# Row statistics of the first edge stage, computed two trips ahead and in front of the tensor product inputs

## The diff under test

On VectorE the statistics of a trip (`norm_stats`) are moved from the start of the trip before it, where they stood ahead of the products, to the end of the trip two before it, in front of the tensor product inputs. On GpSimd their powers (`inv_norms`) go behind the gathers and scatters, for the trip after next. On ScalarE the squares go in front of the exponentials and the copies of the second transposes.

```diff
@@ gpsimd
                 if l == 0:
                     inv_norms(Trip(0, 0))
+                    inv_norms(Trip(0, 1))
                 def edge_trip(tr):
-                    if l == 0 and tr.has(1, ETRIPS):
-                        inv_norms(tr.shift(1))
                     if tr.has(ahead, ETRIPS):
                         gathers(tr.shift(ahead))
                     if tr.has(-1, ETRIPS):
                         scatters(tr.shift(-1))
+                    if l == 0 and tr.has(2, ETRIPS):
+                        inv_norms(tr.shift(2))
@@ scalar
                         norm_and_messages(tr.shift(1))
                         radial_out(tr.shift(1))
+                    if tr.has(2, ETRIPS):
+                        squares(tr.shift(2))
                     ac.wait_ge(S["d_ready"], cnt(ph, "d_ready", tr))
                     ac.activation(pc[:, :, :], dd[:, :, :], ACT.Exp).then_inc(S["exp_done"], 1)
                     inputs_t(tr)
-                    if tr.has(2, ETRIPS):
-                        squares(tr.shift(2))
@@ vector
                     norm_stats(Trip(0, 0))
                     norm_rows(Trip(0, 0))
+                    norm_stats(Trip(0, 1))
                     inputs(Trip(0, 0))
                     def edge_trip(tr):
-                        if tr.has(1, ETRIPS):
-                            norm_stats(tr.shift(1))
                         products(tr)
                         if tr.has(1, ETRIPS):
                             norm_rows(tr.shift(1))
                         if tr.has(-1, ETRIPS):
                             attention(tr.shift(-1))
                         first_outputs(tr)
+                        if tr.has(2, ETRIPS):
+                            norm_stats(tr.shift(2))
                         if tr.has(1, ETRIPS):
                             inputs(tr.shift(1))
```

## The program it belongs to

```python
mu = jnp.mean(s, axis=-1, keepdims=True)
var = jnp.var(s, axis=-1, keepdims=True)
s_n = (s - mu) * jax.lax.rsqrt(var + EPS) * gamma_s + beta_s
rms = jnp.sqrt(jnp.mean(jnp.sum(v * v, axis=-1), axis=-1, keepdims=True) + EPS)
v_n = v / rms[..., None] * gamma_v[None, :, None]
...
msg_s = (s_n @ Ws_src)[src] + (s_n @ Ws_dst)[dst]
msg_v = jnp.einsum('ncx,cd->ndx', v_n, Wv_src)[src] + jnp.einsum('ncx,cd->ndx', v_n, Wv_dst)[dst]
w1 = rbf @ W_rbf
m1_s, m1_v = _cg_tp(msg_s, msg_v, y0, y1, w1[:, :CS], ...)   # products of message, edge attributes, radial weights
a = jnp.sum(leaky(m1_s @ W_alpha) * alpha_dot, axis=-1)       # attention, softmax over the edges of a node
val_s, val_v = gated(m1_s @ Ws_val, m1_v @ Wv_val)
m2_s, m2_v = _cg_tp(val_s, val_v, y0, y1, w2_ss, ...)         # second tensor product
agg = jax.ops.segment_sum(alpha * h(m2_s, m2_v), dst, num_segments=n)
```

## Baseline

| what | value |
|---|---|
| median of 3 runs | 5783.19 us (5777.97 to 5790.87) |
| the profiled execution, its span | 5781.43 us, 5779.6 us |
| busy share of the span: PE, DVE, ACT, POOL | 70%, 71%, 43%, 69% |
| stretch 420 to 1500 us, inside the first edge stage (1080 us): PE, DVE, ACT, POOL busy | 915.1, 923.3, 380.6, 781.5 us |
| granted TensorE clock there | 0.78 |
| one trip there (L1655 on DVE starts at 1000.40 and again at 1028.44) | 28.04 us |

### Profiler output for the unedited kernel

One profiled execution on the slowest core, in us unless ns is written; L12 is line 12 of the kernel. 1 busy time (PEld: TensorE's weight loads), 2 busy tenths in 40 slices (PEclk: granted clock), 3 DMA queues, 4 the chain that ended last, 5 costly groups with the idle time before them and its releaser, 6 DMA issues.

```text
span 5779.6 us, 96082 instructions
## 1 busy us (share of the span) xinstructions
PE 4073.7 (70%) x19079; PEld 3130.0 (54%) x19079; DVE 4085.8 (71%) x12820; ACT 2488.5 (43%) x5292; POOL 3973.4 (69%) x4703
## 2 busy tenths in 40 slices
PE   2688888888846667776555577775555799976665
PEld 1466666666645545444555544444555455546655
DVE  2588888888869964544988845454666566658998
ACT  0233333333325543332666633333777444434555
POOL 2577777777624468886666678886888777766666
PEclk9687777777877878887655578887777899986666
DMA  5411111111158842222455422223565322225555
GB/s 182 133 36 35 35 35 35 35 35 36 30 136 232 234 109 53 53 53 72 153 164 164 151 59 55 55 55 106 185 185 185 79 60 62 61 57 179 182 182 164
DMA packets 760876, 594.36 MB, mean 103 GB/s; under 512 B 307759, under 2 KB 643135, under 8 KB 760720
## 3 DMA queue, kind: packets, MB, share of 16 engines
q1 hardware_dynamic: 603152, 449.29, 26.5%
q0 software_dynamic: 157568, 143.55, 10.5%
HBM read 361.87 MB, written 245.17 MB: 105 GB/s over the span
## 4 chain that ended last, share of the span: by engine, by line
DVE 30%; issue 20%; PE 19%; POOL 16%; DMA 6%; ACT 4%; SPq 3%; POOLq 1%; DVEq 1%; ACTq 0%
POOL agg L822 6%; PE ps L1176 5%; DVE nbs L1892 4%; PE ps L1260 3%; POOL G L792 3%; DVE R L1885 3%; DMA agg<-OUT,scid 3%; PE ps L1286 2%; DVE angk L1825 2%; POOL nrs L876 2%; PE ps L1348 2%; DMA es_in<-in_edge_attr 2%; SPq L680 2%; PE ps L1290 1%; DVE R L1878 1%
## 5 line engine op out<-in xcount | busy, mean ns | idle before, releaser
L822 POOL DMA_INDIRECT agg<-OUT,scid x800 | 1045.1, 1306 | 327.2 <-issue 255.6
L1561 DVE TENSOR_TENSOR PR<-ps,WT 128x500 f32<-128x500 f32 (+1 forms) x500 | 329.7, 676 | 710.6 <-PE ps L1348 689.9
L1176 PE MATMUL ps<-ident,X 128*128 128x128 f32 x1176 | 270.6, 373 | 693.2 <-ACT XR L1116 660.8
L1400 PE MATMUL ps<-nwm,WT 128*128 128x128 f32 (+1 forms) x3136 | 678.0, 385 | 5.2 <-DVE R L1875 4.2
L1400 PEld LDWEIGHTS ps<-nwm,WT 128*128 128x128 f32 x3136 | 627.5, 285 | 7.8 <-ACT WT L1107 5.7
L792 POOL DMA_INDIRECT G<-tab_a,gidx x400 | 519.2, 1298 | 136.3 <-issue 128.2
L1286 PE MATMUL ps<-rb,PR 128*125 128x193 f32 (+2 forms) x1600 | 540.4, 425 | 95.0 <-ACT O L1040 43.0
L1176 PEld LDWEIGHTS ps<-ident,X 128*128 128x128 f32 x1176 | 178.1, 188 | 734.7 <-issue 734.6
L792 POOL DMA_INDIRECT Y<-in_x,gidx x300 | 413.8, 1379 | 208.5 <-issue 208.2
L876 POOL TENSOR_TENSOR nrs<-nrs,mhalf 128x4 f32<-128x4 f32 x392 | 420.3, 1072 | 71.8 <-POOL nrs L875 71.8
L1176 PE MATMUL ps<-ident,es_in 125*16 125x125 f32 (+2 forms) x800 | 154.3, 329 | 365.0 <-DMA es_in<-in_edge_attr 359.9
(11 more groups left out here) (257 smaller groups left out, 10720.8 us busy)
## 6 DMA issues: line engine op xcount, KB each, us to landing
X<-tab_a SPq DMA_DIRECT2D x196, 322.0 KB, 3.6
agg<-zeros SPq DMA_DIRECT2D x24, 1568.0 KB, 19.1
AG<-agg SPq DMA_DIRECT2D x98, 384.0 KB, 3.0
tab_a<-Y SPq DMA_DIRECT2D x100, 322.0 KB, 4.0
AG<-agg SPq DMA_DIRECT2D x98, 328.0 KB, 4.4
AG<-agg SPq DMA_DIRECT2D x98, 324.0 KB, 3.4
AG<-agg SPq DMA_DIRECT2D x98, 322.0 KB, 3.3
X<-tab_b SPq DMA_DIRECT2D x98, 322.0 KB, 3.8
```

Of the source, the lines that this page charges most:

```text
L822: gp.indirect_dma_start(agg[:, :], bass.IndirectOffsetOnAxis(ap=scid[b][:, j:j + 1], axis=0), OUT[b][:, j, :], None, bounds_check=AROWS - ...
L1176: return pe.transpose(dst, src, ident[0:parts, 0:parts])
L1400: pe.matmul(NPO[b][:, j // 2, o + 32:o + w], NT[b][:, j * NP:(j + 1) * NP], nwm[l][:, :], start=True, stop=True)
L1561: ve.tensor_tensor(PR[c][0:w, :], psF[0:w, c, 0:EC], wT[tr.b][c][0:w, 0:EC], ALU.mult)\
```

## Forecast, written ahead of the run

VectorE was taken as nearest to a limit; with the change a loop through ScalarE's squares takes 31.7 us a trip against 28.0, 3.7 us more in 50 trips, about 183 us: 5965 us, range 5860 to 6060.

## On the chip

Run time went up by 3.1%.

| what | before | after |
|---|---|---|
| median | 5780.58 us (4 runs, 5775.65 to 5790.87) | 5962.85 us (4 runs, 5949.99 to 5971.96) |
| ratio to before, 95% interval | | 1.0313 (1.0295 to 1.0332) |
| span of the profiled execution | 5779.6 us | 5959.5 us |
| PE, DVE, ACT, POOL busy in the span | 70%, 71%, 43%, 69% | 69%, 69%, 42%, 65% |
| second LK on VectorE of 50, last LK | 214.12, 1602.92 us | 221.57, 1779.90 us |

LK is the first step of the first outputs on VectorE, once in every trip, so its starts count the trips; the table leaves out the first, which holds the start of the stage. The span grew by 179.9 us, and 177.0 us of that lies before the last LK: the other stages kept their time. Busy time hardly changed either (VectorE 4085.8 before, 4100.8 after); the new time is waiting.

A forecast was written before the change was run, and what follows sets the result against it.

The forecast's parts named there:

- two trips ahead: First edge stage: statistics moved this far remove VectorE's wait for GpSimd's powers, 64.3 us in 41 trips, 1.57 us a trip.
- The loop through the squares: Every first-edge-stage trip: inputs wait for statistics, these for ScalarE's squares behind the last weight copy; 31.7 us against 28.0.
- the loop's 31.7 us: Sum per trip: 12.5 us to last weight copy, squares 1.0, sum over them 0.93, inputs 3.9, to second output copy 13.3.
- The prediction's way to a faster kernel: Messages and radial weights at TensorE's full clock: squares some 4 us earlier, time down to about 5670 us; faster 0.08.
- the way from the output copy to the last weight copy: Loop term: end of second copy of first outputs (1022.11) to end of last weight copy (1034.65), 12.5 us.
- From the end of the inputs to the output copy: Loop term: TensorE, ScalarE and the products need 13.3 us (1008.79 to 1022.11) up to the second output copy.
- a lower clock there: Inputs' transposes on TensorE, behind the new idle stretch: a lower clock would cost more; no size given.
- The old trip: First edge stage before the change: 50 trips of 28.0 us, the length the loop was compared with.
- 3.7 us forecast: Added time in each of 50 trips of the first edge stage, about 183 us in all.
- The gain: VectorE's waits for powers (1.57 us a trip) and squares (0.71 us): at most about 2.3 us a trip, 114 us in all.

## Review

### Why the prediction was right, and where its steps were off

The forecast was 5965 us, slower by about 183 us; measured were 5962.85 us against 5780.58 us. The main cause of the slowdown is that VectorE's statistics were put in front of the tensor product inputs. There they cost time twice: they wait for ScalarE's squares, which stand behind the copies of the radial weights, and they no longer cover TensorE's transposes of the inputs. With the squares done ahead of the weight copies and all else as changed, the kernel took 5861.44 us, 101 us less than after the change and 79 us more than before it. So the larger part, 101 of 181 us, is the wait for the squares. The other 79 us come with the statistics' place. In the traces this is lost cover: with the squares early, VectorE's way to the end of the inputs was 2.9 us longer a trip than before, and the way from there to the next trip, which the statistics had left, only 1.1 us shorter.

**What the change really moves.** Read in order, its "two trips ahead" is a swap of neighbours. On VectorE the end of a trip was inputs of the next trip, then statistics of the trip behind that; now it is statistics, then inputs. On GpSimd the order of powers, gathers and scatters is the same list as before with the loop boundary elsewhere. Only the two swaps, on VectorE and ScalarE, act. Moving the squares alone gave 1.0011 times the time before (0.9987 to 1.0035). Moving the statistics (and their powers, in their old order) alone, with the squares left at the end of ScalarE's trip, gave 6188.03 us. So the swap on VectorE is what costs, and the swap on ScalarE makes it cheaper.

**The loop through the squares.** The prediction closed a loop: output copy, messages, weight copies, squares, sum over the squares, inputs, back to the output copy. In the trace after the change it is there: in a long trip the sum over the squares starts 3.89 us late, on the end of the squares, and the inputs behind it stand still although their messages had been copied 7.2 us before. The Trainium skill, Perfetto Trace Analysis, section Tensor Engine Instruction (MATMUL, LD_WEIGHTS), says that VectorE and ScalarE work strictly first in, first out. The trace agrees: nothing of the inputs, from the copy at 1053.98 us on, passed the waiting sum.

**A step that was off: the loop does not close in every trip.** The prediction let each of the 50 trips take the loop's 31.7 us. The trips alternate instead, 30.3 to 30.6 and 34.3 to 34.5 us, once the first few are over. In the short ones TensorE had the full clock (1.00) in the weights, the squares were there in time, and VectorE's own list and TensorE's chain set the length; in the long ones it had 0.50, and the loop set it. The mean, 32.47 us, is near the 31.7 by a balance of long trips above it and short ones below; that the number fits so closely is partly luck. The prediction's way to a faster kernel, the full clock in messages and weights, came true in half of the trips (1.00 from 1006.5 to 1016.5 us, over both of them in one short trip), but those did not even come back to the old mean of 28.93 us. In a short trip VectorE's own list took 16.0 us from the output copy to the end of the inputs, with the statistics now in it, and the chain from there to the next output copy 14.5 us.

**Terms that were mis-sized.** In the long trip that ends at 1072.3 us, the way from the output copy to the last weight copy was 14.0 us instead of 12.5, because the messages ran wholly at half clock. From the end of the inputs to the output copy were 14.4 us instead of 13.3: the transposes of the inputs came behind an idle stretch of TensorE and took 2.76 us at a granted clock of 0.54 for them and what follows. The prediction had read them from this one trip of the kernel before:

```profile
1009.27 1.55 PE L1176 MATMUL ps<-ident,EE 125*128 125x125 f32 x12
```

That trip was the quickest kind. In 400 to 1500 us the same transposes took 1.55 to 2.76 us before, 2.34 us in the mean, and 2.76 us in every trip after the change. The prediction said that a lower clock there would cost more, but gave it no term in the sum. That the idle stretch is what lowered the clock is not shown: with the squares early TensorE stood idle for 0.57 us there, and the transposes had 0.50 all the same. The old trip, too, was taken as 28.0 us from one place; the mean is 28.93. New and old were low by nearly the same (0.8 and 0.9 us), so the difference, 3.7 us forecast and 3.53 measured, came out well; this, too, was luck.

**The gain.** The prediction saw that the wait for GpSimd's powers would go, and it went (64.3 us in 41 trips before, none after). It bought nothing, since new waits behind TensorE took its place: per trip in 400 to 1500 us of the trace, VectorE waited 1.62 us for the transposes of the inputs, 1.53 us for the second outputs and 0.66 us for the first outputs, where before the three were together 0.2 us.

What stays open is how the 79 us divide between the transposes that lie bare and their lower clock; no run held one of them fixed. The run with the squares early gives a hint: where its transposes had a granted clock of 0.78 and took 1.88 us, the trip took 29.2 us, near the old mean of 28.93 us; where they had 0.50 and took 2.76 us, it took 31.1 to 31.4 us.

### What to carry to other kernels

Before moving a step "ahead" in hand-interleaved lists, write both lists out in order: a move by one more trip may be a swap with one neighbour, and then the question is what that neighbour releases. A step that other engines wait for (here the inputs) should not stand behind one that only VectorE needs later, above all when that one waits for something late on another engine. Work with slack is useful where it covers the answer time of another engine; taking it from there lays that time bare, here at 79 us in 50 trips.

### What the runs showed of the hardware

- TensorE's clock and the length of the trips alternated together after the change. With the same instructions in each trip, the radial weights ran at a granted clock of 1.00 in one trip and, with the messages, at 0.50 in the next, and trips of 30.5 and 34.4 us alternated nearly to the end of the stage. With a longer wait in each trip (statistics in front, squares back at the end of ScalarE's trip) nearly all trips took about 37.5 us, and the clock of 400 to 1500 us fell from 0.76 to 0.68. The long trips so grew by 3.1 us, but the mean trip by 4.8 us (32.47 to 37.28 us), since the short trips at the full clock were gone.
- The time can keep still while waits move: with the squares moved alone, VectorE's wait for them fell from 24.7 us to 0.4 us in 38 trips, and the time was the same within 0.4%.
